# A fused tower kernel: the S4 mode tables built inside the field slots instead of in a stage of their own

## The chip, the cores and the metric

The kernel runs on 1 core of one Trainium2 chip. The metric is device time in microseconds (us) of one execution; lower is better. Five engines work side by side with an instruction queue each: TensorE (PE; its weight loads are PEld), VectorE (DVE), ScalarE (ACT), GpSimd (POOL) and SyncE (SP), which issues most of the DMAs. They meet only through semaphores: an instruction waits until a semaphore has reached a number, and raises another when it is done. There is no scheduler; what each engine does, and in which order, is written out by hand.

## What is computed

Five blocks in a row on 4 sequences of 1024 bytes with 64 features each: a tokenizer that turns the bytes into a field, an attention over axes, a mixture of experts, an S4 stack of 4 layers, and a second mixture. All is float32. Two pieces matter here. The field:

```python
h = gelu(conv1d(onehot, w1, b1, 3)); h = gelu(conv1d(h, w2, b2, 2))
ctx = sigmoid(conv1d(h, w3, b3, 1))          # per byte
amps = emb[bytes] * ctx
for s in range(4):                            # scales
    z = xd / (abs_w * widths[s])              # xd: position minus centre of the byte
    basis_total += exp(-0.5*z*z) * cos(phase + 2*pi*z) * amp_scale * scale_weights[s]**2
field = einsum('bsp,bsd->bpd', basis_total, amps)
```

and the convolution kernel of each S4 layer, which depends on parameters alone:

```python
dtA = (-exp(Alog) + 1j*Aim) * exp(log_dt)     # [64 channels, 64 modes]
K = 2*real(einsum('hn,hnl->hl', C*(exp(dtA)-1)/A, exp(dtA[:,:,None]*arange(L))))
```

## The kernel before

The **mode tables** are exp(dtA t) for t = 0..127, with real and imaginary part, for 4 layers of 64 channels: 16 units of 16 channels, each a 128 x 2048 block. Each unit is needed in two forms in DRAM, with modes on the partitions (`p_dram`) and with time on the partitions (`v_dram`), and its product with the coefficients gives the taps (`k_dram`). The S4 layers read them much later.

Before, the tables are a stage of their own, ahead of the field. GpSimd multiplies rate and turns by t (`exponents` L508, `turned` L516), VectorE brings the phase into one turn (`phases` L1446), ScalarE takes sine and exponential (`sines`, `decay`, L582 to L589), VectorE multiplies the two (`product`, L1491). TensorE transposes the product in groups of four channels (L894) and makes the taps. VectorE and ScalarE copy the transposes out (L1466, L612), VectorE the taps (`table_out`, L1472). SP stores each chunk (L406 to L426). The loop has 4 steps, one layer each, of 4 chunks; the tokenizer's convolutions for one batch, the gather of token rows and the context go in between: batch i with layer i. The rows of rates that the tables start from come out of some 90 short VectorE operations on 128x128 tiles (L1330 to L1429) in the front of the kernel, and need the S4 parameters, which SP loads.

Then come the **field slots**, n = 0..15: four batches of four scales. A slot has 8 byte tiles of 128 bytes. For each, ScalarE makes the Gaussian (`ering`, L682, 128x1024, a ring of 4), and TensorE adds two 128x512 matmuls into two PSUM banks. VectorE multiplies the finished banks with the slot's cosine table (`summed`, L1600), and one pair of matmuls embeds the result (`embedded`). For the next batch, in the four slots of this one, VectorE prepares squared distances (`squares`, L1579, L1582), weights (L1588) and cosine arguments, which TensorE makes from digits of the position (`turns`); ScalarE takes the sine of a whole batch, 128x4096, at once (`tables`, L665). After the last slot VectorE begins the layer norm of the attention (L1642).

Of the kernel before, what the change touches and what calls it, by code (L numbers as in the profile page):

```python
# [14 lines left out]
I32 = mybir.dt.int32  # L15
# [22 lines left out]
RING = 4  # L38
# [7 lines left out]
C_MA, C_MB = 587, 588  # L46
C_ALL = 590
# [4 lines left out]
def tower_kernel(nc, a):  # L52
    ctx = ExitStack()
    with ctx:
# [14 lines left out]
        ctx_dram = nc.dram_tensor("context_row", [B * L], F32, kind="Internal").ap()  # L69
# [17 lines left out]
        def cut(off, *shape, parts=P, dt=F32):  # L87
# [6 lines left out]
            if len(shape) == 1:  # L94
# [10 lines left out]
        pe_t = cut(0, D, P)  # L105
        ph_t = cut(8192, D, P)
        ph_f = cut(8192, D * P)
        ph_i = cut(8192, D * P, dt=I32)
        o = 16384
        xb = cut(o, 1032, dt=I32); o += 1032  # L110
        oh = cut(o, 1032); o += 1032
        h1 = cut(o, 1028); o += 1028
        h2 = cut(o, 1026, parts=64); o += 1026
        w1r = cut(o, 448); o += 448
        w2r = cut(o, 640, parts=64); o += 640
        w1t = cut(o, 4, P); o += 512
        w2t = cut(o, 5, D); o += 320
        w3t = cut(o, 3, parts=64); o += 4
        b1c = cut(o, 1); o += 1
        b2c = cut(o, 1); o += 1  # L120
        b3c = cut(o, 1); o += 1
        ldt = cut(o, 2); o += 2
        dtc = cut(o, 2); o += 2
        row = cut(o, 26, 2, N); o += 26 * 2 * N
        tin = cut(o, 7, 2, 2, N); o += 7 * 4 * N
        rt = cut(o, 3, NL, D); o += 3 * NL * D
        coef = cut(o, D + 32); o += D + 32
        zk = cut(o, P, parts=64); o += P
        skip = cut(o, NL, 16); o += NL * 16
        assert o <= 32768, o  # L130

        vout = [w[:, :, :, :].rearrange("p a b c -> p (a b c)").rearrange("p (h t) -> p h t", t=P) for w in (xd, xq)]
        kst = ampw[:, :, :, :, :].rearrange("p a b s d -> p (a b s d)").rearrange("p (k g t) -> p k g t", k=2, t=P)

        xsq = [cut(8192 * j, NT, L) for j in range(2)]
        tab = [cut(16384 + 4096 * j, SC, L) for j in range(2)]
        tab_i = [cut(16384 + 4096 * j, SC, L, dt=I32) for j in range(2)]
        ering = cut(24576, RING, L)  # L140
        hb = cut(28672, 2, L)
        oneh = cut(30720, B * NT, 64)
        wts = [w[:, :, :, :].rearrange("p a b c -> p (a b c)").rearrange("p (t k e) -> p t k e", t=NT, e=64)
               for w in (xd, xq)]
# [25 lines left out]
        pd = cut(22528, DIGITS, B * NT)  # L170
        pr = cut(22688, B * NT, SC, DIGITS)
        vv = cut(23328, B * NT, SC)
        ang = cut(23456, 2, B * NT, SC)
        angr = cut(23712, 2, B * NT, SC)
        accs = sb("accs", [P, 512])

        crow = accs
# [49 lines left out]
        flat4 = lambda t: t[:, :, :, :].rearrange("p a b c -> p (a b c)")  # L227
# [19 lines left out]
        def every_chunk(f):  # L247
# [44 lines left out]
            "const_in w_in id_in xt_in row_in x_in pos_in s_in vt_in pt_in t0_in "  # L292

            "tin_ready wt_ps wt_out rt_ps rt_out row_act row_dve "

            "oh_ready gat_ps amp_out c1_ps h1_ready c2_ps h2_ready c3_ps ctx_row ctx_stored ctx_in "

            "turned_ready phase_ready sin_done arg_ready exp_done p_ready v_ps v_out_dve v_out_act coef_ready "
            "chunk_used k_out zk_ready zk_stored "

            "d_order f_order m_order s_order wait_taken "

            "id_ready xt_ready xt_ps xt_out fs_ps val_sin dig_ready u_ps u_out tang_ready t_done xsq_ready w_ready "
# [1741 lines left out]
```

## Time and profile before

| what | us |
|---|---|
| median of 3 runs (1372.22 to 1380.96) | 1372.73 |
| the profiled execution, its own time | 1382.91 |
| its span, first to last instruction | 1381.1 |
| TensorE busy | 902.0 (65%) |
| VectorE busy | 775.0 (56%) |
| ScalarE busy | 464.4 (34%) |
| GpSimd busy | 177.6 (13%) |

The profiled execution is one execution with the hardware profiler on; durations and waits are read from it. An engine's busy time is an average over stages with different limits, so the stages have to be looked at one by one. L12 is line 12 of the kernel.
### The profile page before, as it was taken

All of it is one profiled execution on the core that took longest, in us unless ns stands there. A gap on an engine that the chain in (4) does not pass through costs nothing. (4 is left out here: it accounts for less than half of the span.)

```text
span 1381.1 us, 11876 instructions
## 1 busy us (share of the span) xinstructions
PE 902.0 (65%) x4560; PEld 424.7 (31%) x4560; DVE 775.0 (56%) x1092; ACT 464.4 (34%) x508; POOL 177.6 (13%) x69
## 2 busy tenths in 40 slices
PE   1004655658369898989589579444444446589998
PEld 1002333334023343434253233333324242222222
DVE  0887876764574545430554554776777774631232
ACT  0005345352245556566340213122222222312232
POOL 0615472720000000000000000102020200000000
PEclk9999876759679999999878779776767776665688
DMA  2203333334000000000200200845464600000000
GB/s 39 71 0 124 136 138 123 137 160 198 8 0 0 0 0 0 0 0 0 36 10 0 91 31 16 247 191 157 168 198 162 202 0 16 1 0 0 8 9 15
DMA packets 71154, 93.13 MB, mean 67 GB/s; under 512 B 30560, under 2 KB 65152, under 8 KB 65864
## 3 DMA queue, kind: packets, MB, share of 16 engines
q1 hardware_dynamic: 71112, 92.59, 20.0%
q8 instruction: 24, 0.39, 0.1%
q14 instruction: 18, 0.15, 0.0%
HBM read 57.70 MB, written 34.88 MB: 67 GB/s over the span
## 5 line engine op out<-in xcount | busy, mean ns | idle before, releaser
L844 PE MATMUL ps<-big 128*32 128x128 f32 (+8 forms) x1904 | 401.5, 507 | 71.4 <-POOL big L547 58.5
L844 PEld LDWEIGHTS ps<-big 128*32 128x32 f32 (+6 forms) x1904 | 151.9, 172 | 301.7 <-issue 254.7
L682 ACT ACTIVATE big<-big,amp 128x1024 f32<-128x1024 f32 x128 | 145.8, 1147 | 104.8 <-PE ps L844 104.6
L844 PE MATMUL ps<-big,xd 128*128 128x512 f32 x256 | 119.6, 621 | 24.6 <-DVE xd L1588 19.7
L844 PE MATMUL ps<-big,xq 128*128 128x512 f32 x256 | 118.5, 618 | 9.8 <-ACT big L682 9.8
L894 PE MATMUL ps<-cst,big 128*128 128x128 f32 x256 | 50.3, 358 | 103.2 <-DVE big L1491 54.9
L547 POOL TENSOR_TENSOR big<-xq,big 128x512 f32<-128x512 f32 x16 | 24.8, 1557 | 611.9 <-DVE xq L1845 611.9
L2005 DVE TENSOR_TENSOR big<-big,ps 128x512 f32<-128x512 f32 x64 | 43.6, 687 | 97.9 <-ACT big L817 97.4
L519 POOL TENSOR_TENSOR big<-big,cst 128x2048 f32<-128x2048 f32 x16 | 75.6, 4738 | 112.2 <-DVE big L1491 67.6
L817 ACT ACTIVATE big<-ps,big 128x512 f32<-128x512 f32 x64 | 43.8, 687 | 121.7 <-PE ps L844 121.6
L844 PEld LDWEIGHTS ps<-big,xd 128*128 128x128 f32 x256 | 49.0, 197 | 94.6 <-issue 71.7
L1600 DVE TENSOR_TENSOR big<-ps,big 128x512 f32<-128x512 f32 x32 | 20.6, 686 | 98.2 <-issue 91.8
L894 PEld LDWEIGHTS ps<-cst,big 128*128 128x128 f32 x256 | 39.4, 184 | 118.2 <-issue 64.3
L844 PEld LDWEIGHTS ps<-big,xq 128*128 128x128 f32 x256 | 49.0, 197 | 77.4 <-issue 76.6
L1165 PE MATMUL ps<-big,pos 128*32 128x128 f32 x512 | 23.8, 373 | 69.3 <-DVE pos L1890 69.3
L511 POOL TENSOR_TENSOR big<-big,cst 128x2048 f32<-128x2048 f32 x16 | 57.6, 3609 | 47.5 <-PE ps L844 47.5
L1567 DVE TENSOR_SCALAR big<-ps,cst 128x512 int32<-128x512 f32 x32 | 22.6, 746 | 72.3 <-PE ps L844 72.3
L867 PE MATMUL ps<-cst,big 128*128 128x128 f32 x14 | 3.5, 426 | 80.3 <-DVEq L1430 50.3
L1491 DVE TENSOR_TENSOR big<-big 128x2048 f32<-128x2048 f32 x16 | 46.1, 2926 | 17.2 <-ACT big L584 17.2
L589 ACT ACTIVATE big<-big,cst 128x2048 f32<-128x2048 f32 x16 | 31.7, 1999 | 65.9 <-DVE big L1450 65.9
L1165 PEld LDWEIGHTS ps<-big,pos 128*32 128x32 f32 x512 | 21.8, 156 | 71.1 <-DVE pos L1890 52.8
L779 ACT ACTIVATE pos<-ps 128x512 f32<-128x512 f32 x16 | 9.6, 597 | 88.2 <-PE ps L1165 88.2
(347 smaller groups left out, 1226.5 us busy)
## 6 DMA issues: line engine op xcount, KB each, us to landing
mode_tables<-big SPq DMA_DIRECT2D x16, 1024.0 KB, 4.1
big<-mode_tables_t SPq DMA_DIRECT2D x4, 4096.0 KB, 13.5
big<-mode_tables SPq DMA_DIRECT2D x4, 4096.0 KB, 12.4
big<-taps SPq DMA_DIRECT2D x4, 4096.0 KB, 26.4
mode_tables_t<-xd SPq DMA_DIRECT2D x8, 1024.0 KB, 4.4
mode_tables_t<-xq SPq DMA_DIRECT2D x8, 1024.0 KB, 4.2
pos<-_BS_continuous_positions SPq DMA_DIRECT2D x1, 2048.0 KB
big<-in_x SPq DMA_DIRECT2D x8, 256.0 KB, 6.0
```

The costliest lines, as they stand in the source:

```text
L511: pool.tensor_tensor(pe_t[:, hs, :], rate.rearrange("p (h a) -> p h a", a=1).broadcast_to([P, HCH, P]), trow.rearrange("p (a t) -> p a t", ...
L519: pool.tensor_tensor(ph_t[:, hs, :], turns.rearrange("p (h a) -> p h a", a=1).broadcast_to([P, HCH, P]), trow.rearrange("p (a t) -> p a t" ...
L547: pool.tensor_tensor(unit(uu, u), xc4[:, 8 * u:8 * u + 8], bias_now.rearrange("p (a d) -> p a d", a=1).broadcast_to([P, 8, D]), ALU.add)\
L589: A(ph_t[:, hs, :], ph_t[:, hs, :], ACT.Sin, scale=TWO_PI, bias=n3pi).then_inc(s["sin_done"], 1)
L682: A(ering[:, i % RING], xsq[b % 2][:, st], ACT.Exp, scale=tok[:, NT * b + st, 2 + sc:3 + sc]).then_inc(s["e_done"], 1)
L817: A(h8[:, n % 8, :], ps[:, n % 3, :], ACT.Relu, bias=b1e[:, e:e + 1]).then_inc(s["hid_out"], 1)
L844: return pe.matmul(out, lhsT, rhs, start=start, stop=stop)
L894: ins = pe.transpose(ps[:, 5 + gg % 2, P * q:P * q + P], pe_t[:, 4 * gg + q, :], ident)
L1165: ins = pe.matmul(ps[32 * q:32 * q + 32, 4 + g // 4, P * (g % 4):P * (g % 4) + P], sbt[:, 4 * g + q, :], back(pt[:, 4 * g + q, :]), start= ...
L1491: TT(pe_t[:, hs, :], pe_t[:, hs, :], ph_t[:, hs, :], ALU.mult).then_inc(s["p_ready"], 1)
L1567: ins = TS(tab_i[b % 2][:, sc, 512 * hf:512 * hf + 512], ps[:, 6 + hf, :], 2.0 ** MANT, cst[:, C_PH:C_PH + 1], ALU.mult, ALU.add)
L2005: TT(w, w, ps[:, 3 + n % 2, :], ALU.mult).then_inc(s["hw_out"], 1)
```

## The change

The stage of mode tables is gone; each field slot n now also builds unit n. What is new for that:

- The units are made with time on the partitions. Rates and turns are stored once in DRAM (`r_dram`) and loaded per unit as a row broadcast over all partitions, by SP: `rb` (one buffer) and `tb`. ScalarE's exponential takes t as its per-partition scale (`decays`), so GpSimd has no part in the tables any more.
- The batch's cosine tables are made slot by slot (128x1024, a ring of 3), and so are the weights; the Gaussians have a ring of 6, the squares a ring of 12 tiles instead of two sets of 8.
- In the front, the S4 parameters, the small convolution parameters and the scattered loads of `L1_attn_D` are issued by ScalarE's queue. The four batches' convolutions are written out without a loop, two batches in flight, and the context is turned on TensorE instead of through DRAM.
- The short VectorE operations for coefficients and layer rows (`mode_rows`, from the second reciprocal row on) move into slot 0, and TensorE transposes these rows there (`table_turns`).
- The attention's weights are loaded behind the last taps.

The core of the diff (left out: the tile offsets, the front's conv code, the names):

```diff
+            def rates(u):
+                load(rb, dram(r_dram, u * UH * N, [[0, P], [1, UH * N]]), s["rb_in"])
...
+            def store_modes(u):
+                sp.wait_ge(s["v_ready"], u + 1)
+                load(v_dram[u // 4][:, (u % 4) * UH * P:(u % 4 + 1) * UH * P], vb[u % 2].rearrange("p h k n -> p (h k n)"),
+                     par["v_stored"][u % 2])
...
+            for n in range(SLOTS):
+                store_modes(n)
+                if n + 1 < UNITS:
+                    rates(n + 1)
+                if n + 2 < UNITS:
+                    sp.wait_ge(s["tm_done"], n + 2)
+                    turns(n + 2)
+                if n >= 1:
+                    store_turned(n - 1)
+                if n >= 2:
+                    store_taps(n - 2)
...
+            for q in range(4):
+                load(skip[32 * q:32 * q + 32], dram(a["L1_attn_D"], q, [[0, 32], [D, NL], [4, 16]]), s["skip_in"])
...
+            def decays(u):
+                act.wait_ge(s["rb_in"], 16 * u + 16)
+                A(rb, rb, ACT.Exp, scale=cst[:, C_TC:C_TC + 1]).then_inc(s["ue_done"], 1)
+            def waves(u):
+                act.wait_ge(s["ph_ready"], u + 1)
+                A(vb[u % 2], vb[u % 2], ACT.Sin, scale=TWO_PI, bias=n3pi).then_inc(s["us_done"], 1)
...
+                    if st == 1 and n:
+                        turned_out(n - 1, 1)
...
+                    if st == 4 and n:
+                        turned_out(n - 1, 3)
+                if n + 1 < UNITS:
+                    decays(n + 1)
+                    waves(n + 1)
+                act.wait_ge(s["tang_ready"], n + 1)
+                A(tab[n % TRING], tab[n % TRING], ACT.Sin, scale=TWO_PI, bias=n3pi).then_inc(s["t_done"], 1)
...
+            def mode_turn(u, g):
+                bank = 5 + g % 2
+                if g == 0:
+                    pe.wait_ge(s["v_ready"], u + 1)
...
+                if g == 3:
+                    pe.wait_ge(s["p_out_a"], 2 * u + 1)
+                for q in range(4):
+                    ins = pe.transpose(ps[:, bank, P * q:P * q + P],
+                                       vb[u % 2][:, 4 * g + q].rearrange("p k n -> p (k n)"), ident)
+                ins.then_inc(s["tr_ps"], 1)
...
+                    if st in (1, 3, 4, 6):
+                        mode_turn(n, (0, 0, 1, 1, 2, 2, 3)[st])
...
+                    if st == 7:
+                        if n:
+                            taps(n - 1)
...
+            def modes(u):
+                v.wait_ge(s["ue_done"], u + 1)
+                v.wait_ge(s["us_done"], u + 1)
+                TT(vb[u % 2], vb[u % 2], rb.rearrange("p h (a n) -> p h a n", a=1).broadcast_to([P, UH, 2, N]), ALU.mult)\
+                    .then_inc(s["v_ready"], 1)
...
                 if n:
                     summed(n - 1)
+                modes(n)
+                if n + 1 < UNITS:
+                    turned(n + 1)
+                turned_out(n, 0)
...
+                if n == 0:
+                    mode_rows()
+                turned_out(n, 2)
...
+                if b + 1 < B and sc != 2 and n:
+                    squares(b + 1, sc if b or sc == 3 else 0)
+                if n + 1 < SLOTS:
+                    turns_out(n + 1, 1, 7)
+                    turned_in(n + 1)
+                if b + 1 < B and sc == 2:
+                    if b == 0:
+                        squares(b + 1, 1)
+                    squares(b + 1, 2)
+                if n:
+                    taps_out(n - 1)
```

How TensorE's queue looks in the slots. Before, from one embedding to the next (xd holds the weights of the batch, ampw the embedding, amp and ampw together the cosine arguments):

```order
L844 MATMUL ps<-big,ampw 64x512 x2
L844 MATMUL ps<-big,xd 128x512 x10
L844 MATMUL ps<-amp,ampw 128x512 x2
L844 MATMUL ps<-big,xd 128x512 x6
L844 MATMUL ps<-big,ampw 64x512 x2
```

Now, from one end of the taps to the next in a middle slot (L940 are the transposes of the unit, 128x128, the L816 of 32x128 its taps):

```order
L816 MATMUL ps<-big 128x512 x4
L940 MATMUL ps<-cst,big 128x128 x4
L816 MATMUL ps<-big 128x512 x2
L816 MATMUL ps<-amp,ampw 128x512
L816 MATMUL ps<-big 128x512 x2
L940 MATMUL ps<-cst,big 128x128 x4
L816 MATMUL ps<-big 128x512 x2
L940 MATMUL ps<-cst,big 128x128 x4
L816 MATMUL ps<-big 128x512 x2
L816 MATMUL ps<-big,ampw 64x512 x2
L816 MATMUL ps<-amp,ampw 128x512
```

Sixteen transposes and sixteen tap matmuls have come between the tile matmuls (x2 is one tile); behind this piece stand tile 6, the fourth group of transposes, tile 7 and the taps.

How ScalarE's queue looks where the tables change. Before, at the end of a batch (L682 are the Gaussians):

```order
L682 ACTIVATE big<-big,amp 128x1024 x22
L665 ACT_TABLE_LOAD
L665 ACTIVATE big<-big,cst 128x4096
L682 ACT_TABLE_LOAD
L682 ACTIVATE big<-big,amp 128x1024 x10
```

Now, at the end of every slot (L645 are the Gaussians, L566 the decays, L570 the waves, L657 the cosine table, L628 the copies of transposes):

```order
L645 ACTIVATE big<-big,amp 128x1024 x3
L566 ACTIVATE xq<-xq,cst 128x1024
L570 ACT_TABLE_LOAD
L570 ACTIVATE big<-big,cst 128x2048
L657 ACTIVATE big<-big,cst 128x1024
L645 ACT_TABLE_LOAD
L645 ACTIVATE big<-big,amp 128x1024 x2
L628 ACTIVATE xd<-ps 128x512
```

The sine, with a table load on each side, comes once a slot instead of once a batch, the decays stand ahead of it, and the first copy of a unit's transposes stands behind two Gaussians of the next slot.

SP's queue in the slots is new. It repeats:

```order
L364 DMA mode_tables_t<-big 128x2048 [waits v_ready]
L364 DMA xq<-mode_rows 128x1024
L364 DMA xq<-mode_rows 128x1024 [waits tm_done]
L364 DMA mode_tables<-xd 128x2048 [waits p_out_a,p_out_d]
L364 DMA taps<-xq 4x1x128 [waits k_out]
```

The load of the next rates (second row) is issued directly behind the store of the unit that SP waited for.

## Rows read from the trace of the kernel before

**Rows 1.** Windows by stage: us, busy (instructions) by engine, TensorE clock, DMA share, GB/s.

```profile
0.00:105.00 105.00, 8.09 (x39) 6.74 (x39) 62.08 (x115) 6.99 (x10) 29.88 (x14) 1.00 0.16 36
105.00:350.00 245.00, 148.76 (x1028) 88.57 (x1028) 170.15 (x138) 106.26 (x98) 104.25 (x24) 0.78 0.38 144
350.00:392.00 42.00, 8.33 (x17) 2.05 (x17) 28.45 (x34) 13.11 (x12) 0.00 (x0) 0.54 0.01 0
392.00:673.00 281.00, 264.93 (x634) 105.98 (x634) 118.36 (x151) 161.83 (x136) 0.00 (x0) 0.96 0.00 0
```

**Rows 2.** Timeline of the front: start, us, engine, line, operation, [idle before <- releaser].

```profile
11.29 0.47 SPq L364 DMA_DIRECT2D big<-in_L_attn_log_dt  x1
11.80 13.52 SPq L364 DMA_DIRECT2D big<-in_L_attn_D  x4
...
38.72 0.21 ACT L571 ACTIVATE big<-big 128x2 f32<-128x2 f32 x1 [36.71 <-DMA big<-in_L_attn_D]
...
64.35 10.87 DVE L1369 TENSOR_SCALAR prm<-prm 128x4 f32<-128x4 f32 x4
...
77.73 0.23 DVE L1384 TENSOR_SCALAR big<-big 128x128 f32<-128x128 f32 x1
...
93.23 0.23 DVE L1429 TENSOR_SCALAR big<-big 128x128 f32<-128x128 f32 x1
```

**Rows 3.** Timeline of TensorE alone while the tables are made.

```profile
261.74 1.97 PE L894 MATMUL ps<-cst,big 128*128 128x128 f32 x8 [1.92 <-DVE xd L1466]
...
333.70 1.08 PE L844 MATMUL ps<-big 128*32 128x128 f32 x32
334.71 1.96 PE L844 MATMUL ps<-prm,big 64*128 64x26 f32 x16
336.61 1.09 PE L894 MATMUL ps<-cst,big 128*128 128x128 f32 x8
...
339.14 5.52 PE L844 MATMUL ps<-big 128*32 128x128 f32 x52
...
346.25 2.74 PE L844 MATMUL ps<-big 64*1 64x512 f32 x12 [1.59 <-ACT big L647]
```

**Rows 4.** Timeline of TensorE alone in the field slots.

```profile
391.97 8.36 PE L844 MATMUL ps<-big,xd 128*128 128x512 f32 x12 [19.71 <-DVE xd L1588]
...
463.62 8.35 PE L844 MATMUL ps<-big,xq 128*128 128x512 f32 x12 [4.88 <-ACT big L682]
...
652.91 14.00 PE L844 MATMUL ps<-big,xq 128*128 128x512 f32 x32
```

**Rows 5.** Groups of 391 to 673: operation, xcount, busy us, mean ns, idle before.

```profile
L682 ACT ACTIVATE big<-big,amp 128x1024 f32<-128x1024 f32 x124 | 141.4, 1148 | 104.7 <-PE ps L844 104.6
...
L1582 DVE TENSOR_TENSOR big<-big 128x2048 f32<-128x2048 f32 x12 | 27.5, 2293 | 0.4
...
L1600 DVE TENSOR_TENSOR big<-ps,big 128x512 f32<-128x512 f32 x32 | 20.6, 686 | 98.2 <-issue 91.8 <-PE ps L844 6.4
...
L1579 DVE TENSOR_SCALAR big<-pos,prm 128x1024 f32<-128x1024 f32 x24 | 16.9, 746 | 0.0
...
L682 ACT ACT_TABLE_LOAD x3 | 3.8, 1283 | 0.1
```

**Rows 6.** Groups of the whole span, on the page: ScalarE's 2048 wide sine.

```profile
L589 ACT ACTIVATE big<-big,cst 128x2048 f32<-128x2048 f32 x16 | 31.7, 1999 | 65.9 <-DVE big L1450 65.9
```

**Rows 7.** DMA issues of 110 to 145: KB each, median us to landing.

```profile
mode_tables<-big SPq DMA_DIRECT2D x4, 1024.0 KB, 4.3
...
big<-in_x SPq DMA_DIRECT2D x2, 256.0 KB, 5.7
```

**Rows 8.** Windows of one microsecond in a stall of TensorE, columns of rows 1.

```profile
461.00:462.00 1.00, 0.00 (x0) 0.00 (x0) 0.95 (x3) 0.98 (x2) 0.00 (x0) 1.00 0.00 0
462.00:463.00 1.00, 0.00 (x0) 0.00 (x0) 0.94 (x2) 0.99 (x2) 0.00 (x0) 0.88 0.00 0
```

**Rows 9.** Timeline of VectorE behind the last slot: the first row sum.

```profile
672.85 0.68 DVE L1642 TENSOR_REDUCE lnw<-ht 128x8 f32<-128x512 f32 x1
```

More of the change, by code:

```diff
@@ L37 @@
 SLOTS = B * SC
-RING = 4
+RING = 6
+XRING = 12
+TRING = 3
+UH = 16
+UNITS = NL * D // UH
 DIGITS = 5
@@ new lines, in turns @@
+            def turns(m, hf, bank):
+                b, sc = m // SC, m % SC
+                if sc == 0 and hf == 0:
+                    pe.wait_ge(s["dig_ready"], b + 1)
+                rows = slice(32 * hf, 32 * hf + DIGITS)
+                mm(ps[:, bank, :], fs[rows, sc], dig[rows, b % 2]).then_inc(s["u_ps"], 1)
+            first_conv(0)
+            gathered(0)
+            first_conv(1)
+            gathered(1)
+            for sc in range(SC):
+                ins = pe.transpose(ps[0:ROWS2, 5, P * sc:P * sc + P], fpad[:, sc], ident)
@@ new lines, in _ @@
+            ins.then_inc(s["fs_ps"], 1)
+            second_conv(0)
+            first_conv(2)
+            gathered(2)
+            third_conv(0)
+            second_conv(1)
+            first_conv(3)
+            gathered(3)
+            third_conv(1)
+            second_conv(2)
+            context(0)
+            context(1)
+            third_conv(2)
+            second_conv(3)
+            context(2)
+            third_conv(3)
+            pe.wait_ge(s["h1_ready"], 2 * B)
+            for hf in range(2):
+                turns(0, hf, 2 + hf)
@@ L991, in _ @@
+            taps(SLOTS - 1)
             turn_out(B - 1)
@@ L1443, in _ @@
-            v.nop().then_inc(s["rt_out"], 1)
-            def phases(i, c, order):
-                v.wait_ge(s["turned_ready"], i * 4 + c + 1)
-                w = ph_i[:, c * HCH * P:(c + 1) * HCH * P]
-                order(TS(w, ph_f[:, c * HCH * P:(c + 1) * HCH * P], cst[:, C_PH:C_PH + 1], None, ALU.add))
-                TS(w, w, (1 << MANT) - 1, ONE_BITS, ALU.bitwise_and, ALU.bitwise_or).then_inc(s["phase_ready"], 1)
-            od(v.memset(coef, 0.0))
-            for c in range(CHUNKS):
-                phases(0, c, od)
@@ L1515, in _, with squares @@
[L1515 to L1520 removed]
+                v.wait_ge(s["amp_out"], i + 1)
+                od(TT(pc[:, DIGITS, i * NT:i * NT + NT], tok[:, i * NT:i * NT + NT, 0], cst[:, C_BP:C_BP + NT], ALU.add))
+            def squares(b, k):
+                if b:
+                    t = NT * b + 2 * k - XRING
+                    if t >= 0:
+                        v.wait_ge(s["e_done"], 32 * (t // NT) + 24 + t % NT + 2)
+                j = (NT * b // 2 + k) % (XRING // 2)
+                for st in range(2 * k, 2 * k + 2):
+                    ins = TS(xsq[(NT * b + st) % XRING], pos[:, b, :], pc[:, DIGITS, NT * b + st:NT * b + st + 1], None,
+                             ALU.subtract)
+                od(ins)
+                TT(xsq2[j], xsq2[j], xsq2[j], ALU.mult).then_inc(s["xsq_ready"], 1)
@@ L1521, in _ @@
+            token_rows(0)
+            one_hot(2)
+            v.wait_ge(s["fs_ps"], 1)
+            TC(fs.rearrange("p s q -> p (s q)"), ps[0:ROWS2, 5, :]).then_inc(s["fs_out"], 1)
+            turned(0)
+            v.wait_ge(s["pos_in"], 16)
+            squares(0, 0)
+            token_rows(1)
+            one_hot(3)
+            squares(0, 1)
+            token_rows(2)
+            squares(0, 2)
+            squares(0, 3)
+            token_rows(3)
             od(v.memset(pc[:, 0], 0.0))
-            od(TT(pc[:, DIGITS].rearrange("p (b t) -> p b t", b=B), tok[:, :, 0].rearrange("p (b t) -> p b t", b=B),
-                  bcr(cst[:, C_BP:C_BP + NT], B), ALU.add))
```

875 lines of the change are left out of this document (407 added, 468 removed).

## The prediction

> **What bounds the kernel now.** I read the span by stages first. Two stretches come ahead of the sixteen field slots: 245 us from 105 to 350 in which the mode tables are made, with TensorE busy 149, VectorE 170 and ScalarE 106, so that no engine is full, and 42 us from 350 to 392 with TensorE busy 8 [rows 1]. From 392 to 673 the slots keep TensorE busy 265 of 281 us [rows 1]. A slot without a stall is 32 records (16 matmuls of 128x512, two records each) in 14.0 us [rows 4]; with the small matmuls and stalls the mean is 281/16 = 17.6. So the tables are bound by a chain over engines that wait in turn, and the slots by TensorE while ScalarE is busy only 162 and VectorE 118 of the 281 [rows 1]. That is the room the change goes into. From 673 on 708 us are left as they are.
>
> **The change, part by part.** I set three points: T0, the first tile of slot 0 (392 before [rows 4]); the length of a slot; and the first row sum of the layer norm (672.85 before [rows 9]).
>
> *T0.* The tables go, and with them their loops; left is the token chain of four batches. The head is ScalarE's queue: it now issues the loads of the S4 rows itself, ten small ones (0.47 by one of them [rows 2], some 5 us), then four scattered loads that took 13.5 us to issue on SP [rows 2]. I take 13.5 here too; bounds are 2 (as small ones) and 27 (the first exponential of before, 38.7, less 11.8 [rows 2]). So ScalarE's first exponential is at about 21. VectorE's rate rows, the first one-hot and three weight copies are some ten operations, 4 us, so the first convolution starts at 25. TensorE then has, per batch, first convolution 8 matmuls at 0.87 (14.0/16 [rows 4]) = 7.0, the gather 1.96, the second 5.52 - 1.08 = 4.4, the third 2.74 [rows 3]: 16.1, four times 64. It starts on the slow clock, which costs 8.36 - 12 x 0.4375 = 3.1 [rows 4]. That is 92. VectorE's small token rows are not in the way: four of them took 10.87 us beside a GpSimd multiplication [rows 2], which is gone; alone, a wider 128x128 row took 0.23 [rows 2]. Behind the last batch come two gelus, a table load, the context's copies, turns and sigmoid, and the weights (1.4): about 10. T0 = 102, with 88 to 118 as its bounds.
>
> *Slot 0* also holds the S4 rows moved out of the front. VectorE does them in 15.7 us (77.73 to 93.46 [rows 2]) between a table half and its second turned block, from T0 + 12; TensorE waits for them after tile 5 (the transposes of these rows), some 9 us, and takes the last two tiles on the slow clock. Slot 0 is 36.
>
> *A middle slot.* TensorE: 14.0 of tiles, 16 transposes at 1.09/8 = 2.2 [rows 3], taps 1.08 [rows 3], the embedding's two column halves 1.1 (as the taps, side by side), two lone table matmuls 2 x 0.87: 20.1. ScalarE: 8 exponentials at 1.148, decays 1.15, waves 2.0, the table's sine (1024 wide, priced as an exponential) 1.15, two loads at 1.28, two copies at 0.7 [rows 5, 6]: 17.4. VectorE: mode product 2.3, phases 3.0 (four times 0.746), four PSUM reads 2.8, sums 1.4, weights 1.4, table mask 0.7, taps 0.9, and squares 1.5 + 2.3 in twelve of the slots [rows 5]: 16. None is over 20.1, so the order decides. I follow a slot from T, its tile 0, which stands behind the taps of the slot before last. VectorE's copy of these taps waits for them and the sums stand behind it: 0.9 + 1.4, then the product 2.3: T + 4.6. TensorE is ready for the first turned block at T + 3.5 and waits 1.1. At T + 4.6 SP, which waits for the product, issues the 1 MB store and behind it the 0.5 MB of the next rates into the one buffer that the product has just read. Two x loads that make up that size, issued among such stores, landed 5.7 us after issue [rows 7]; with half a microsecond for the store's issue that is T + 10.9. ScalarE made its eighth exponential at about T + 4.7 (it may run six tiles ahead) and waits: with it wait the waves, the sine and the next slot's exponentials. Then 1.15 + 1.28 + 2.0 + 1.15 + 1.28 + two exponentials 2.3 + a copy 0.7 = 9.9: T + 20.8. Only that copy frees the bank for TensorE's fourth turned block, which stands ahead of tile 7 and is due at T + 17.6 + 1.1: TensorE waits 2 to 3 us. Block 0.55, tile 1.75, taps 1.08: the next T is 24.2, with hand-overs 24.4. Bounds: 20.1 from below; from above the whole of the work that any tile now has beside its slot, 17.6 + 245/16 = 32.9 [rows 1].
>
> *The third slot of a batch* (three times) has squares that wait for two exponentials of the next slot, and the position digits, behind the table: VectorE comes to the sums about 3 us later, in the first batch 5: +11. TensorE then waits over 4 us; I count the clock's 3.1 three times: +9. Three field transposes: +2.
>
> *The end.* Behind the last tile: taps 1.1, their copy 0.9, the sums 1.4, then VectorE waits for embedding, field copy and the last taps (2.3) and copies them: the layer norm starts 6.8 after the tile where it was 1.3 [rows 9], so +5.6 on the end of slot 15. The attention weights are issued about as late against their reader; 0 to 2.
>
> Sum: 102 + 36 + 15 x 24.4 + 11 + 9 + 2 + 5.6 = 531.6 against 672.85: 141 saved. The profiled execution took 1382.9 (span 1381.1); the median of the runs is 1372.7, 10 less. I forecast 1372.7 - 141 = 1231.7.
>
> **TensorE's clock.** In a stall of 4.88 us in the slots of before the granted clock went from 1.00 to 0.88 in its last full microsecond, so to 0.5, 1.2 GHz, and the 12 records behind it took 8.35 instead of 5.25 [rows 4, 8]; after one of 1.92 us in the table stage eight transposes took 1.97 instead of 1.09 [rows 3, 8]. My slots stop for 1.1 and 2 to 3 us, between these; I take the clock as held, because the work between is as dense as in those slots, where the clock was still at 1.00 three microseconds into the stall [rows 8]. The Trainium skill (TensorE: Matmul & The Clock Gate, HAM oscillation — how this bites in real kernels) describes kernels in which a wait in every tile throws the array back to the half clock again and again; by that rule each slot pays and rival 2 is the time.
>
> **Rivals.**
> 1. *The loop is shorter.* If the rates land with the store still under way, ScalarE's copy comes in time, and TensorE's 20.1 plus the wait of 1.1 make the slot, 21.3: 15 x 3.1 = 46 less, 1186. For: the DMA engines have nothing else to do from 392 on [rows 1]. Against: here too a store goes ahead of the load [rows 7]. 0.17.
> 2. *The clock falls in every slot.* 15 x 3.1 less the 9 already counted = 38 more: 1269. 0.17.
> 3. *The table load costs more than its row.* The row is 1283 ns, and the idle time ahead of three of them was 0.1 us in all [rows 5]. 0.03. The Trainium skill (ScalarE: Activation LUTs, What ACT_TABLE_LOAD costs) adds about 1.38 us of draining to each switch; two more switches in the loop would make the slot 27.2 and the time 1273; the trace disagrees.
> 4. *The change does not do what it says:* the two stages add up, because each tile waits for its table part. Slot 32.9, with no clock loss on top: 15 x 8.5 - 9 = 118 more, 1350. For: the stage of before was such a chain. Against: buffers of two units and six tiles. 0.06.
> 5. *Slower.* In the slots TensorE stays at 1.2 GHz: its own 20.1 become 40.2, which hides all other waits: 15 x 15.8 - 9 = 228 more, 1460. It decides from 24.4 + 141/15 = 33.8 us a slot, that is when some 70% of the work runs slow. For: the table stage ran at 0.78 with TensorE 61% busy [rows 1]. Against: after both stalls full work brought the clock back within twelve records [rows 4]. 0.04.
>
> **How the numbers follow.** Forecast 0.53, rivals 0.17, 0.17, 0.03, 0.06, 0.04. A measurement of this kernel can tell about 1% from no change. Within 1% is half of rival 4, where its slots come out longer still: 0.03; slower is rival 5: 0.04; faster by over 1% is the rest: 0.93. The forecast's own error is 14 us for T0 and 2 us a slot, 33 together. Range: from 1175, below rival 1, to 1295, above rivals 2 and 3; outside lie rivals 4 and 5 and ends of the others.
>
> **What would show it.** Right: first tile of slot 0 near 102; slots of 24 us with TensorE waiting for the mode product at the first turned block and for a ScalarE copy at the fourth; ScalarE idle some 6 us a slot with a rates load as releaser; third slots some 3 us longer; slot 0 near 36. Wrong: ScalarE never waiting for a load (then rival 1), a granted clock well under 1 in the slots (2 or 5), a TensorE that waits for its exponentials within a slot, or a T0 past 118.

## The result and the profile after

Four runs of the changed kernel gave a median of 1254.8 us (1250.0 to 1259.3), four of the kernel before beside them 1376.1 (1372.2 to 1381.0): a ratio of 0.912, with an interval of 0.907 to 0.917. The forecast was 1231.7 with a range of 1175 to 1295. The profiled execution took 1254.4 us with a span of 1252.5. In what follows a ratio leaves out executions over 1.5% above the fastest of the same kernel, and a median holds them all.

By stages, as in [rows 1] (columns there): the front, slot 0, the slots 1 to 15 up to the end of the taps behind slot 15's last tile.

```profile
0.00:121.62 121.62, 85.54 (x321) 34.62 (x322) 47.19 (x110) 31.99 (x45) 0.40 (x5) 0.90 0.24 59
121.62:154.78 33.16, 23.97 (x63) 11.44 (x63) 24.85 (x63) 20.54 (x20) 0.00 (x0) 0.74 0.19 64
154.78:547.30 392.52, 334.22 (x1330) 144.54 (x1328) 222.10 (x267) 238.13 (x220) 0.00 (x0) 0.92 0.34 118
```

What was 105 to 350 and 350 to 392 is gone; the slots took 392.5 + 33.2 instead of 281, with TensorE busy 334 of 392.5 at a granted clock of 0.92. The timeline of the front and of slot 0, ScalarE's queue and TensorE:

```profile
6.88 22.43 ACTq L542 DMA_DIRECT2D xq<-in_L_attn_D  x4
29.34 1.28 ACT L556 ACT_TABLE_LOAD   x1 [29.34 <-issue]
...
34.99 10.25 PE L816 MATMUL ps<-big 128*128 128x512 f32 x16 [23.26 <-DVE big L1395]
...
121.62 5.59 PE L816 MATMUL ps<-big 128*128 128x512 f32 x8 [3.63 <-DVE big L1524]
...
146.88 1.11 PE L980 MATMUL ps<-cst,big 128*128 128x128 f32 x4 [9.19 <-DVEq L1631]
```

The four loads of `L1_attn_D` took 22.4 us to issue, where SyncE took 13.5 before [rows 2]; only then ScalarE makes its first exponential, and TensorE starts its first convolution at 35 and slot 0 at 121.6. In slot 0 it waits 9.2 us for the S4 rows.

One middle slot, from its tile 0 at 262.79 to the next at 288.00, TensorE alone (L940 are the transposes of the unit, called turned blocks here):

```profile
262.79 3.70 PE L816 MATMUL ps<-big 128*128 128x512 f32 x8
267.31 0.66 PE L940 MATMUL ps<-cst,big 128*128 128x128 f32 x4 [0.82 <-DVE big L1551]
...
278.95 1.98 PE L816 MATMUL ps<-big 128*128 128x512 f32 x4
284.19 0.66 PE L940 MATMUL ps<-cst,big 128*128 128x128 f32 x4 [3.25 <-ACT xd L628]
284.69 1.88 PE L816 MATMUL ps<-big 128*128 128x512 f32 x4
286.50 1.08 PE L816 MATMUL ps<-xd,xq 128*32 128x128 f32 x32
287.51 0.66 PE L957 MATMUL ps<-cst,accs 128*128 128x128 f32 x4
288.00 2.31 PE L816 MATMUL ps<-big 128*128 128x512 f32 x5
```

It waits 0.8 us at the first turned block for VectorE's product (L1551) and 3.25 at the fourth for a copy of ScalarE (L628). Where that copy comes from is read from VectorE, SyncE and ScalarE in the same stretch:

```profile
264.98 2.28 DVE L1551 TENSOR_TENSOR big<-big,xq 128x2048 f32<-128x2048 f32 x1
...
267.29 0.33 SPq L364 DMA_DIRECT2D mode_tables_t<-big  x1
267.66 1.39 SPq L364 DMA_DIRECT2D xq<-mode_rows  x2
...
274.65 1.15 ACT L566 ACTIVATE xq<-xq,cst 128x1024 f32<-128x1024 f32 x1 [6.97 <-DMA xq<-mode_rows]
275.82 1.28 ACT L570 ACT_TABLE_LOAD   x1
277.12 2.01 ACT L570 ACTIVATE big<-big,cst 128x2048 f32<-128x2048 f32 x1
279.03 1.13 ACT L657 ACTIVATE big<-big,cst 128x1024 f32<-128x1024 f32 x1
280.18 1.28 ACT L645 ACT_TABLE_LOAD   x1
281.47 2.19 ACT L645 ACTIVATE big<-big,amp 128x1024 f32<-128x1024 f32 x2
283.56 0.57 ACT L628 ACTIVATE xd<-ps 128x512 f32<-128x512 f32 x1
```

The product ends at 267.26, the rates load is issued behind the store and lands at 274.65 while ScalarE waits 7 us, and the copy is done 9.5 us later. This slot is one of several lengths: from taps to taps the slots 2 to 14 took 24.9 to 30.8 us. Over the whole stretch from 120 on the two groups stand like this, the idle time in front of them and its releasers last:

```profile
L940 PE MATMUL ps<-cst,big 128*128 128x128 f32 x256 | 44.5, 301 | 53.6 <-ACT xd L628 30.7 <-DVE big L1551 22.9
L566 ACT ACTIVATE xq<-xq,cst 128x1024 f32<-128x1024 f32 x15 | 17.2, 1149 | 110.3 <-DMA xq<-mode_rows 110.3
```

The first row sum of the layer norm, 672.85 before [rows 9], is at:

```profile
552.50 0.68 DVE L1685 TENSOR_REDUCE lnw<-ht 128x8 f32<-128x512 f32 x1
```

So 120.4 us are saved up to there. What lies behind it took 700.0, and 708.2 before, by the same code; in the twelve experiments below it took 693 to 713.

### The profile page after: what moved, and what is told of

Its sections match the earlier page's. It is cut to its first block and busy times, and to the rows that moved or that the text cites. A ratio compares the mean times of both kernels' runs of the same rounds, so it can differ in the third digit from the quotient of the medians.

```text
span 1252.5 us, 11834 instructions
## 1 busy us (share of the span) xinstructions
PE 910.0 (73%) x4588; PEld 414.3 (33%) x4588; DVE 692.7 (55%) x1101; ACT 466.9 (37%) x537; POOL 43.8 (3%) x36
## 5 line engine op out<-in xcount | busy, mean ns | idle before, releaser
L816 PE MATMUL ps<-big 128*128 128x512 f32 (+9 forms) x1856 | 627.2, 587 | 96.9 <-POOL big L518 58.5
L816 PEld LDWEIGHTS ps<-big 128*128 128x128 f32 (+7 forms) x1856 | 230.2, 189 | 417.4 <-issue 339.7
L645 ACT ACTIVATE big<-big,amp 128x1024 f32<-128x1024 f32 x128 | 141.8, 1142 | 45.5 <-PE ps L816 45.3
L789 ACT ACTIVATE big<-ps,big 128x512 f32<-128x512 f32 x64 | 44.0, 687 | 109.7 <-PE ps L816 109.7
L940 PE MATMUL ps<-cst,big 128*128 128x128 f32 x256 | 44.5, 301 | 53.6 <-ACT xd L628 30.7
L1204 PE MATMUL ps<-big,pos 128*32 128x128 f32 x512 | 23.9, 374 | 68.9 <-DVE pos L1935 68.9
L940 PEld LDWEIGHTS ps<-cst,big 128*128 128x128 f32 x256 | 33.2, 153 | 97.6 <-ACT xd L628 39.8
L566 ACT ACTIVATE xq<-xq,cst 128x1024 f32<-128x1024 f32 x16 | 18.4, 1149 | 117.8 <-DMA xq<-mode_rows 117.8
L1558 DVE COPY xd<-ps 128x512 f32<-128x512 f32 x32 | 22.0, 688 | 68.1 <-PE ps L940 68.1
L1566 DVE COPY xq<-ps 128x512 f32<-128x512 f32 x16 | 11.1, 691 | 74.2 <-PE ps L816 74.2
L1512 DVE TENSOR_SCALAR big<-ps,cst 128x512 int32<-128x512 f32 x32 | 23.9, 749 | 44.2 <-PE ps L816 44.2
L816 PE MATMUL ps<-amp,ampw 5*128 5x512 f32 x64 | 37.5, 700 | 4.7 <-DVE ht L1545 4.7
L1551 DVE TENSOR_TENSOR big<-big,xq 128x2048 f32<-128x2048 f32 x16 | 36.5, 2281 | 0.0
L816 PE MATMUL ps<-xd,w4l 64*64 64x512 f32 x128 | 33.0, 820 | 3.3 <-DVE xd L1944 3.3
L740 ACT ACTIVATE big<-ps 128x512 f32<-128x512 f32 x16 | 13.0, 858 | 54.8 <-PE ps L816 54.8
L570 ACT ACTIVATE big<-big,cst 128x2048 f32<-128x2048 f32 x16 | 32.0, 2002 | 0.2
L715 ACT ACTIVATE big<-ps,big 128x512 f32<-128x512 f32 x16 | 11.0, 687 | 55.1 <-PE ps L816 55.0
```

The costliest lines, as they stand in the source:

```text
L570: A(vb[u % 2], vb[u % 2], ACT.Sin, scale=TWO_PI, bias=n3pi).then_inc(s["us_done"], 1)
L645: A(ering[:, i % RING], xsq[(NT * b + st) % XRING], ACT.Exp, scale=tok[:, NT * b + st, 2 + sc:3 + sc]).then_inc(s["e_done"], 1)
L789: A(h8[:, n % 8, :], ps[:, n % 3, :], ACT.Relu, bias=b1e[:, e:e + 1]).then_inc(s["hid_out"], 1)
L816: return pe.matmul(out, lhsT, rhs, start=start, stop=stop)
L940: ins = pe.transpose(ps[:, bank, P * q:P * q + P], vb[u % 2][:, 4 * g + q].rearrange("p k n -> p (k n)"), ident)
L1204: ins = pe.matmul(ps[32 * q:32 * q + 32, 4 + g // 4, P * (g % 4):P * (g % 4) + P], sbt[:, 4 * g + q, :], back(pt[:, 4 * g + q, :]), start= ...
```

## The experiments

Theory A: the loop product, rates load, ScalarE's chain, copy, fourth block sets the slot, and the D loads' issue sets the front. B: TensorE's own work at a fallen clock sets the slot, and the waits only follow. C: ScalarE's own work with its two table loads sets it. D, where named: the moved step held something else. Every edit is against the changed kernel unless it says otherwise. Slots are compared in the traces, from the first tile of slot 0 to the first row sum: 430.9 us after the change. Runs 3 and 12, whose edits touch no slot, took 426.6 and 427.3 there, so some 4 us of a difference can be spread.

**1. Two rate buffers.**

```diff
-        rb = xqf[:, 0:1024]...
+        rb = [w.rearrange(...) for w in (xqf[:, 0:1024], cut(SPARE, 1024))]
...
-                if n + 1 < UNITS:
-                    rates(n + 1)
                 if n + 2 < UNITS:
+                    rates(n + 2)
...
```

> The rates get a second buffer (the 1024 elements behind the mode buffers, which hold two context rows only in the front); SyncE loads rates two units ahead, so ScalarE's decays never wait for a load issued behind the product of the same slot. Theory A (the loop product, rates load, ScalarE's chain, copy, fourth turned block sets the slot): ScalarE's wait of about 7 us for the rates goes, the 3.2 us in front of the fourth turned block goes, a middle slot falls from 25-27.5 us to 21-22.5, and the run is 40 to 60 us shorter than the changed kernel's 1254. Theory B (TensorE's fallen clock and its own work set the slot, the copy is late only because everything is): the wait goes but the slots stay above 24, and the run is within 15 us of 1254. Theory C (ScalarE's own work with its two table loads is the bound): ScalarE waits for nothing, TensorE still waits for its copy, and the run gains 5 to 20 us.

Measured: median 1204.6, ratio to the kernel before 0.877 (0.871 to 0.884); the slots 382.0, 49 less. TensorE in three slots of its trace:

```profile
201.63 1.12 PE L941 MATMUL ps<-cst,big 128*128 128x128 f32 x4 [8.05 <-DVE big L1552]
224.26 0.66 PE L941 MATMUL ps<-cst,big 128*128 128x128 f32 x4 [0.81 <-DVE big L1552]
245.50 0.65 PE L941 MATMUL ps<-cst,big 128*128 128x128 f32 x4 [0.82 <-DVE big L1552]
```

Of the turned blocks only the first still waits: 21.2 us from one to the next, the fourth waits for nothing, and the clock over the slots 1 to 15 is 0.97. That is theory A's number; B and C fall as what sets the slot. What it did not say: behind the first third slot the stall is 8.05, where it was 4.48. The squares and digits that VectorE has to do there take as long as before, and TensorE now comes sooner.

**2. The rates load ahead of the store.**

```diff
                 sp.wait_ge(s["v_ready"], u + 1)
+                if u + 1 < UNITS:
+                    rates(u + 1)
                 load(v_dram...
```

> One line is moved: SyncE issues the next rates load ahead of the 1 MB store of the mode product, both behind the same wait for the product. Theory A with the store as what makes the load late: the load lands 3 to 4 us after its issue, not 7, the wait in front of the fourth turned block goes to under 1 us, and the run is 30 to 45 us shorter than 1254. Theory A with a load that takes its 7 us by itself (0.5 MB written into 128 partitions): it lands only as much earlier as the store's issue took, 0.3 us, and the run is within 8 us of 1254. Theory B: within 15 us of 1254 either way.

Measured: 1227.1, ratio 0.889 (0.881 to 0.896); the slots 392.8, 38 less. The whole run is only 28 shorter, where 30 to 45 was expected; the part behind the slots took 713 us in the profiled execution.

```profile
250.85 0.66 PE L940 MATMUL ps<-cst,big 128*128 128x128 f32 x4 [0.81 <-DVE big L1551]
265.02 0.66 PE L940 MATMUL ps<-cst,big 128*128 128x128 f32 x4 [0.55 <-ACT xd L628]
```

ScalarE's decays start 4.7 us after the product, not 7.4, and the fourth block's wait falls by the same 2.7, to 0.55. The 0.5 MB that goes first still takes over 4 us to land, so the better order alone gives 38 of the 49 us that the second buffer gives.

**3. The D loads on SyncE's queue.**

```diff
 (ScalarE)
-            for q in range(4):
-                load(skip[32 * q:32 * q + 32], ...)
 (SyncE)
                 load(k_dram[l][:, 0:P], zk, s["zk_stored"])
+            for q in range(4):
+                load(skip[32 * q:32 * q + 32], ...)
```

> The four loads of L1_attn_D leave ScalarE's queue and are issued by SyncE behind the sixteen-row stores of zeros (k_dram), where its queue has nothing to do until the second turns load at about 60 us. Theory A for the front (the 22.4 us of issue stand ahead of the first exponential, and everything waits for that): first convolution at 13 to 16 us, not 35, first tile of slot 0 at 100 to 104, not 121.6, the run 17 to 21 us shorter than 1254. Rival (constants, x rows and weights are just as late): first convolution at 25 to 30, the run 5 to 10 us shorter. Also measured here: the issue time of the same four loads on SyncE's queue, 13.5 us as in the kernel before, or 22 us as on ScalarE's queue in the changed kernel.

Measured: 1225.8, ratio 0.894 (0.889 to 0.899): 29 us shorter, more than the 17 to 21 expected.

```profile
25.85 12.40 SPq L364 DMA_DIRECT2D xq<-in_L_attn_D  x4
...
13.13 9.15 PE L816 MATMUL ps<-big 128*128 128x512 f32 x16 [2.43 <-DVE big L1395]
...
93.35 5.96 PE L816 MATMUL ps<-big 128*128 128x512 f32 x8 [4.12 <-ACT big L645]
```

The first convolution comes 21.9 us earlier and slot 0 28.3: more than the loads took. The rest is the clock: from the first convolution to slot 0 it is 80.2 us here and 86.6 in the changed kernel, by the same instructions. Runs 7, 8 and 12, whose first convolution came as early but whose front took 86.5 to 86.6, had slot 0 at 99.7 to 100.7: about 22 us are the loads' and 6 the clock's. On SyncE the four loads took 12.4.

**4. The product ahead of the sums.** One choice of the order is turned round.

```diff
+                modes(n)
                 if n:
                     summed(n - 1)
-                modes(n)
```

> One part of the change is undone: VectorE makes the product of the mode tables ahead of the last slot's sums. Theory A: the product ends 1.3 us earlier in each slot, so do the rates load, the copy and the fourth turned block; the wait at the first turned block goes: slots 1.3 us shorter, the run 12 to 20 us shorter than 1254, so this part of the change cost time. Theory B: slots unchanged, within 6 us of 1254. Theory D (the sums were what the embedding or the free PSUM banks waited for): TensorE gets a new wait ahead of the embedding behind tile 5 or ahead of tile 0, and the run is 5 us or more longer.

Measured: 1246.9, ratio 0.908 (0.903 to 0.913), so by the runs alone not told from the changed kernel; the slots 413.0, 18 less, of which some 4 can be spread.

```profile
251.77 0.66 PE L940 MATMUL ps<-cst,big 128*128 128x128 f32 x4 [3.52 <-ACT xd L628]
275.69 0.66 PE L940 MATMUL ps<-cst,big 128*128 128x128 f32 x4 [3.50 <-ACT xd L628]
```

23.9 from slot to slot, not 25.2, and no wait at the first block: A's 1.3 us. Of what D feared little is seen: the table half behind a field copy waits 2.18, not 1.57. In this kernel the sums ahead of the product cost time.

**5. Turned blocks one tile earlier.** A second choice of the order is turned round.

```diff
-                    if st in (1, 3, 4, 6):
-                        mode_turn(n, (0, 0, 1, 1, 2, 2, 3)[st])
+                    if st in (0, 2, 3, 5):
+                        mode_turn(n, (0, 0, 1, 2, 2, 3)[st])
```

> The other named part of the change is undone: TensorE's turned blocks stand behind tiles 0, 2, 3 and 5 again, not 1, 3, 4 and 6; nothing else is touched. Theory A (what the fourth block waits for is ScalarE's copy behind the rates load, and that comes at the same time after the product): the wait at the first block grows by about 1.75 us, the fourth block is due at the same time and waits the same 3 us, but two tiles (3.5 us) stand behind it and not one: slots 1.75 us longer, the run 18 to 28 us longer than the changed kernel's 1254. Theory D (the place of the blocks does not matter, since TensorE does the same work): within 6 us of 1254.

Measured: 1339.1, ratio 0.973 (0.963 to 0.982): 84 us longer, three times what A allowed. Its slots took 521.0, 90 more. The group of the blocks, and two stretches of one slot (columns of rows 1):

```profile
L940 PE MATMUL ps<-cst,big 128*128 128x128 f32 x256 | 48.7, 323 | 118.8 <-ACT xd L628 65.3 <-DVE big L1551 53.4
```

```profile
296.96:302.58 5.62, 5.62 (x12) 2.56 (x13) 3.10 (x4) 1.15 (x1) 0.00 (x0) 0.70 0.87 241
...
313.75:323.32 9.57, 9.57 (x18) 3.19 (x18) 1.45 (x2) 3.62 (x4) 0.00 (x0) 0.64 0.00 0
```

Three parts make it up. First blocks wait 30.5 us more (53.4 against 22.9); 15 x 1.75 = 26 was expected. Fourth blocks wait 34.6 more (65.3 against 30.7; 4.5 of it in slot 0), which I had put at nothing: the copy comes 16.9 us after the product in both kernels, but behind tile 5 the block stands ahead of the embedding's matmuls and the second table half, 2.2 us a slot that lay in front of it behind tile 6 (15 x 2.2 = 33). Against that, the wait for the S4 rows in slot 0 falls from 9.2 to 3.1 and the 4.7 at the table halves to nothing, so that TensorE is idle 54 us more in all. And over the same slots TensorE is busy 36 us more (396.9 against 360.9): after waits of 2.53 and 3.73 in one slot the granted clock fell towards its lower level, 0.70 and 0.64 over the work behind them, where the changed kernel's slot with 0.82 and 3.25 stayed at 1.00.

**6. The third slot unloaded.**

```diff
-                if b + 1 < B and sc == 2:
-                    if b == 0:
-                        squares(b + 1, 1)
-                    squares(b + 1, 2)
+                if b == 0 and sc == 2:
+                    squares(b + 1, 1)
+                if b + 1 < B and sc == 2:
+                    digits(b + 1)
                 if n:
                     taps_out(n - 1)
-                if b + 1 < B and sc == 2:
-                    digits(b + 1)
 (behind turns_out(n + 1, 0, 7) of the slot)
+                if b + 1 < B and sc == 3:
+                    squares(b + 1, 2)
```

> In the third slot of a batch VectorE makes the position digits ahead of its copy of the taps, where it waits for TensorE, and the third pair of squares moves into the fourth slot, where it waits for the third turned block. Theory A: the sums and the product of the slot behind a third slot come 3.7 us earlier, the stall of 4.5 us at the first turned block of slots 3, 7 and 11 falls to 0.4 to 1, with it the lost clock behind it: the run is 10 to 20 us shorter than 1254. Rival (the slot behind catches up anyway, because the rates load is what it waits for at its end): under 6 us.

Measured: 1243.6 (1228.0 to 1265.0), ratio 0.895 (0.884 to 0.907), too wide to tell. In the trace the slots took 425.2, 6 less than the changed kernel's and 1.4 less than run 3's, which is within the spread.

```profile
210.68 0.66 PE L940 MATMUL ps<-cst,big 128*128 128x128 f32 x4 [0.82 <-DVE big L1551]
227.57 0.66 PE L940 MATMUL ps<-cst,big 128*128 128x128 f32 x4 [3.27 <-ACT xd L628]
```

The stall of 4.5 is gone, but the fourth block of the same slot, which waited 0.8 after the late product, waits 3.27. Over all slots first blocks wait 10.8 us less (12.1 against 22.9) and fourth blocks 5.9 more (36.6 against 30.7), and TensorE's busy time stays (360.5 against 360.9): the rates loop takes about half back and no lost clock is won. By the trace the rival's number is the nearer.

**7. Two buffers, D loads on SyncE and the third slot together**, the edits of 1, 3 and 6.

> The two rate buffers, the skip loads on SyncE and the unloaded third slot together. Theory A: TensorE's own work and the wait at the first block make every slot, 21.2 us, and the first tile of slot 0 stands at 93 to 101: first row sum of the layer norm at about 96 + 34 + 15 x 21.5 + 7 = 459 against 552.5 after the change; the run at 1155 to 1175. If the gains overlap (the third slots' stalls grow to fill what the others gave): 1175 to 1195.

Measured: 1174.2, but with two runs at 1162 and 1167 and two at 1181 and 1183, too far apart for a ratio; the two ranges expected are not told apart by the runs. In the trace the first row sum is at 469.0, 10 later than worked out. Slots are 21.2 as expected, slot 0 starts at 100.0, and of the three stalls behind third slots the first, 4.43, is still there.

**8. And the product first**, the edits of 1, 3, 4 and 6.

> The last kernel with VectorE's product ahead of the sums as well. With two rate buffers the product's time sets no load any more, only TensorE's wait of 0.8 us at the first block: it goes, slots 20.4 us, 8 to 12 us less than the last kernel. Theory D (late sums now hold the embedding or the fields): the same time as the last kernel or a few us longer, with new waits at the embedding.

Measured: 1160.6, ratio 0.841 (0.834 to 0.849); slots 358.0 against 369.0 in run 7, 20.2 from one to the next in the middle. The wait at the first block is gone but for two of 0.6 and 3.2, and the table product behind a field copy waits 2.2, not 1.6. In its slots 1 to 15 TensorE is busy 309 of 319 us.

**9. ScalarE's copy ahead of the next slot's exponentials.**

```diff
-                    if st == 1 and n:
-                        turned_out(n - 1, 1)
...
                 A(tab[n % TRING], ..., ACT.Sin, ...).then_inc(s["t_done"], 1)
+                turned_out(n, 1)
...
```

> Against the changed kernel one ScalarE step moves: the copy of the second turned block, which frees the bank for the fourth, stands right behind the table's sine, ahead of the next slot's first two exponentials and their table load. Theory A: the copy comes 1.28 + 2.2 = 3.5 us earlier, the wait of 3.2 us at the fourth block falls to under 0.5, middle slots fall from 25.2 to about 22, the run is 25 to 40 us shorter than 1254. Theory A2 (the two exponentials, now later by 0.6, hold TensorE at tile 0 or 1 instead): a new wait of TensorE on ScalarE's exponentials, the run under 10 us shorter.

Measured: 1206.3, ratio 0.873 (0.863 to 0.883), 48 us shorter, more than the 25 to 40 expected; the slots 390.3, 41 less, against 49 less with the second buffer.

```profile
L938 PE MATMUL ps<-cst,big 128*128 128x128 f32 x256 | 41.8, 288 | 31.0 <-DVE big L1549 31.0
L566 ACT ACTIVATE xq<-xq,cst 128x1024 f32<-128x1024 f32 x15 | 17.2, 1148 | 102.8 <-DMA xq<-mode_rows 102.8
```

ScalarE still waits 103 us for its load (110 in the changed kernel), but no turned block waits for ScalarE. Runs 1, 2 and 9 cut the loop at three different links.

**10. The S4 rows in the front**, on top of run 8.

```diff
             digits(0)
+            mode_rows()
             for hf in range(2):
                 turns_out(0, hf, 2 + hf)
...
-                if n == 0:
-                    mode_rows()
```

> The fastest kernel so far (two rate buffers, skip loads on SyncE, product first, third slot unloaded) with VectorE's S4 rows (15.9 us) made behind the position digits, where VectorE waits 14.1 us for TensorE's first table product, not in slot 0. If the 9.19 us stall of slot 0 is these rows and nothing else: it goes with the slow clock behind it, T0 comes at most 2 us later, the run is 8 to 11 us shorter than that kernel's 1160.6. Rival (slot 0 waits for ScalarE's first decays or for the table's second half as well): under 4 us.

Measured: 1147.2, ratio 0.833 (0.826 to 0.841); 13 less than run 8, where 8 to 11 was expected. By the traces the slots are 10 shorter (348.0), and slot 0 starts 3.4 earlier, since TensorE's work in the front took 73.9 us, not 80.9, as in runs 1 and 3 without this edit. The first turned block of slot 1 stands 26.0 after slot 0's first tile, not 37.4, and slot 0's first tile waits 6.8 for VectorE, not 3.6. This is the fastest version: 8.6% under the changed kernel (0.833 / 0.912).

**11. Two buffers and early blocks**, the edits of 1 and 5.

> Two rate buffers as in the first experiment, and the turned blocks behind tiles 0, 2, 3, 5. The run with early blocks alone was 85 us longer; its trace shows 31 us more wait at the first block, 35 more at the fourth and 29 more busy time at a granted clock of 0.85, not 0.92. If the fourth block's part and the clock's both hang on the rates loop, they are gone here: first block waits 2.5 us, slots 21.2 + 1.75 = 23, the run 20 to 30 us above the first experiment's 1204. If the clock falls after the 2.5 us wait by itself: slots 25 or more, 50 us or more above 1204.

Measured: 1259.8, ratio 0.912 (0.903 to 0.920): 55 above run 1. The number is that of the second case, its reason only in part.

```profile
241.91 0.66 PE L941 MATMUL ps<-cst,big 128*128 128x128 f32 x4 [2.53 <-DVE big L1552]
242.40 5.29 PE L817 MATMUL ps<-big 128*128 128x512 f32 x8
...
256.00 0.66 PE L941 MATMUL ps<-cst,big 128*128 128x128 f32 x4 [1.03 <-ACT xd L629]
...
267.80 0.66 PE L941 MATMUL ps<-cst,big 128*128 128x128 f32 x4 [2.53 <-DVE big L1552]
268.29 3.60 PE L817 MATMUL ps<-big 128*128 128x512 f32 x8
...
280.79 0.66 PE L941 MATMUL ps<-cst,big 128*128 128x128 f32 x4 [1.63 <-ACT xd L629]
...
292.59 0.65 PE L941 MATMUL ps<-cst,big 128*128 128x128 f32 x4 [2.14 <-DVE big L1552]
```

After a wait of 2.53 the clock fell in one slot (two tiles in 5.29) and held in the next (3.60). Of the 56 us that the slots are longer than run 1's (437.7 against 382.0), TensorE's busy time is 13 (352.3 against 339.4). Without the fall a slot is still 24.8, not 23: the fourth block waits 1.6 though no load is late any more. ScalarE runs at most six tiles ahead, so its eighth exponential needs tile 1, and tile 1 now stands behind the waiting first block; decays, sine and copy come later with it. That the exponentials hang on the block is read from the code and from run 5, where their idle time was 202 us and 45 in the changed kernel; it was not tried by itself.

**12. The D loads in the middle of the front**, on ScalarE's queue.

```diff
             second_out(1)
+            for q in range(4):
+                load(skip[32 * q:32 * q + 32], ...)
             first_out(3)
```

> The four loads of L1_attn_D stay on ScalarE's queue but are issued in the middle of the front, behind the second batch's second convolution, at about 61 us, when SyncE's queue issues nothing. Measured is their issue time alone: 12 to 14 us if in the changed kernel two queues issuing at once made it 22.4, 20 to 24 us if ScalarE's queue is that slow by itself. The first exponential comes at 9 us as with the loads on SyncE; the run's time is no part of the test, TensorE waits for ScalarE in the front.

Measured (one run, 1234.4):

```profile
60.51 2.94 ACTq L542 DMA_DIRECT2D xq<-in_L_attn_D  x2
...
63.49 10.50 ACTq L542 DMA_DIRECT2D xq<-in_L_attn_D  x2
```

13.4 us: ScalarE's queue is not slower than SyncE's (12.4 to 13.5). The 22.4 of the changed kernel came where SyncE's loads were issued and moved too; there SyncE's load of the positions took 3.96 us to issue, and 0.59 in this run, where ScalarE's queue was done. But SyncE's issues do not cover the 22.4: they ended at 13.44, and ScalarE went on for 15.9 us, while SyncE's loads were still moving. The DMA engines then and in this run, columns of rows 1:

```profile
13.44:26.00 12.56, 0.00 (x0) 0.00 (x0) 0.00 (x0) 0.00 (x0) 0.00 (x0) 1.00 0.65 201
```

```profile
64.00:74.00 10.00, 10.00 (x39) 4.06 (x40) 3.81 (x13) 0.00 (x0) 0.00 (x0) 0.85 0.23 3
```

201 GB/s beside the loads in the changed kernel, 3 here. Whether the issuing or the moving made the difference was not tried apart.

## Why the prediction was right

The sign, the size and the mechanism held; the time came out 23 us above the forecast. The first row sum came 21 us later than worked out, 20 of them in T0. That the slots came out near their sum is in part luck, as shown below.

*T0, forecast 102, measured 121.6: the point that failed, in two terms.* "I take 13.5 here too" for the issue of the four D loads: it was 22.4, near the upper bound of 27. The loads were moved not only to another queue but beside another queue's loads; away from those ScalarE's queue took 13.4 (run 12). That is 9 of the 20. "16.1, four times 64": with the clock held TensorE's work between first convolution and slot 0 is 73.9 (runs 1 and 3) with 6.4 of waits, 80.2 in all, where the forecast had 77; and in the profiled execution it was 81.0 and 86.6, since the clock fell there. T0 was past 118, its bound and one of the signs of being wrong that the prediction names.

*Slot 0, forecast 36, measured 33.2.* The wait for the S4 rows was 9.19 where 9 was said, and run 10 shows that nothing else stood behind it.

*The middle slot.* Followed from T, its tile 0: product ended T + 4.5 (forecast 4.6), rates landed T + 11.9 (10.9), copy done T + 21.3 (20.8), the next slot T + 25.2 (24.4). The waits were 0.8 and 3.25 (1.1 and 2 to 3). What was short is the load's landing, 7.0 us after issue, not 5.7 [rows 7]. Runs 1, 2 and 9 cut this loop at three links and each time the fourth block's wait went, or fell to 0.55; run 4 shortened it by 1.3 us and gained 1.3 a slot.

*Third slots and the sum.* The stalls of 4.5 in slots 3, 7 and 11 came as said. The fifteen slots took 392.5 to the taps behind slot 15's last tile; the forecast had 366 + 11 + 9 + 2 = 388. Here terms made up for each other. From taps to taps slots 3, 7 and 11 took 28.6, 28.4 and 30.8, some 10 us more than three others, where 11 + 9 was added; the ten others of slots 2 to 14 took 25.9 on average, 1.5 above 24.4; and slot 15, which makes no table for a next slot, took 18.9 where 24.4 was counted. *The end:* 5.2 us from those taps to the row sum, 6.8 - 1.1 = 5.7 worked out.

*The rivals.* 1 (the load is hidden by itself) was wrong for this kernel, and is what run 1 makes of it: 21.2 us, for 21.3 worked out (run 2: 22.0). 2 (the clock falls in every slot): over the slots the clock was 0.92, with falls behind some 3.2 us waits (four transposes in 1.11 at 176.93) and none behind others (284.19 above). The forecast's "held" was half right: TensorE was busy 334 us, where 15 x 20.1 and the 9 for third slots make 311, yet the fifteen slots came out only 4.5 longer. Run 5 shows how near it was: with one tile's difference in the order the clock falls twice in the slot shown. By the Trainium skill (TensorE: Matmul & The Clock Gate, HAM oscillation — how this bites in real kernels) a wait in every tile throws the array back again and again; run 5's trace agrees (0.70 and 0.64 behind both waits), the changed kernel's does so in some slots. 3 (a dearer table load): 1283 ns with the sine 0.02 behind it in the slot shown. 4 and 5 did not occur: the longest of slots 2 to 14 took 30.8, and no slot stayed at 1.2 GHz.

## What to carry over

Where a stage is folded into the slots of another, follow one slot round: the buffer with one copy, the order on the queue that refills it, and the one copy that frees a bank decide more than the sums of busy time, and the loop can be cut where it is cheapest (here one moved line of ScalarE's or SyncE's list brought 38 to 41 us of slots). A load that moves to another engine's queue is priced with what the other queues issue and move at that moment. Where a waiting block stands in an in-order list matters twice: for what it waits, and for the small work that it was placed ahead of.

## What was not expected of the hardware

- The clock fell without an idle time: TensorE was busy all of 72 to 90 us in the changed kernel's front and the granted clock was 0.50 from 75 to 77. The records from 72.27 on, a third convolution and the two convolutions behind it, took 3.36 and 13.19 us; in run 1 the same ones, from 68.74 on, took 2.74 and 12.16.

```profile
72.00:90.00 18.00, 18.00 (x66) 6.56 (x65) 7.87 (x8) 3.92 (x6) 0.00 (x0) 0.91 0.00 0
```

  Run 1, same columns:

```profile
72.00:90.00 18.00, 18.00 (x74) 6.87 (x72) 9.13 (x18) 4.62 (x8) 0.00 (x0) 1.00 0.00 1
```

  What made it fall there stays open. It is worth some 6 us between two executions of the front, and with the 693 to 713 us of the untouched part behind the slots it sets how small a gain whole runs can show.
- No length of a wait by itself tells whether the clock falls: it held through 3.64 and 3.52 in run 4, fell after 2.53 in run 5, and after 2.53 in run 11 once fell and once held.
- Four scattered loads of 8 KB each took 22.4 us to issue beside another queue's loads and 13.4 alone. What is issued beside or behind them is held up too: the load of the positions took 3.96 us to issue beside them on the other queue, 3.75 behind them on the same queue in the kernel before, and 0.59 in run 12, ahead of them.
